# Image pixels laid side by side for TensorE's weight loads, and the heads' matrices moved into the first three image slots

**Trace summary.** The page is one execution under the profiler, slowest core; times in us unless marked ns, Lnnn a source line. Parts: engine busy times, 40 slices in busy tenths (PEclk is TensorE's granted clock), DMA queues, the critical chain, the costliest instruction groups (busy, mean ns, idle before and its releaser), DMA issues. The chain is left out here.

```text
span 1632.7 us, 35152 instructions
## 1 busy us (share of the span) xinstructions
PE 1466.0 (90%) x9238; PEld 1309.5 (80%) x9239; DVE 995.7 (61%) x3187; ACT 734.5 (45%) x1848; POOL 511.2 (31%) x554
## 2 busy tenths in 40 slices
PE   6699999399999999925999999995999999999997
PEld 4689999266666666625888989895999999999997
DVE  4454443366565556535676767765677777777775
ACT  3333433376666666512555555553333333333332
POOL 2233322026555555650000000000443344443432
PEclk9857767599989899956999999998999999999998
DMA  6457674564444444422333333332233333333331
GB/s 155 109 121 175 163 184 125 135 164 144 136 131 145 141 133 139 152 81 64 97 99 99 101 99 96 101 99 86 84 101 98 100 97 98 98 100 100 100 99 52
DMA packets 189257, 187.82 MB, mean 115 GB/s; under 512 B 26766, under 2 KB 180284, under 8 KB 189212
## 3 DMA queue, kind: packets, MB, share of 16 engines
q1 hardware_dynamic: 157788, 141.22, 30.2%
q0 software_dynamic: 19328, 37.51, 8.4%
q10 hardware_dynamic: 12096, 8.54, 2.1%
HBM read 105.43 MB, written 81.75 MB: 115 GB/s over the span
## 5 line engine op out<-in xcount | busy, mean ns | idle before, releaser
L1549 POOL DMA_INDIRECT yy<-ys,sluc x180 | 186.0, 1033 | 79.6 <-issue 42.9
L1573 ACT ACTIVATE sgs<-ps_g 128x512 f32<-128x512 f32 x135 | 80.6, 597 | 280.9 <-PE ps_u L42 280.9
L1545 POOL COPY sluc<-gidx 128x4 uint32 (+1 forms) x45 | 9.4, 209 | 600.9 <-DVE gidx L1597 409.9
L842 POOL DMA_INDIRECT xs<-x2r,slu x180 | 179.0, 995 | 55.4 <-issue 52.9
L1678 PE MATMUL ps_d<-late,ph 128*128 128x384 f32 x540 | 157.7, 360 | 1.8 <-DVE oo L1636 1.8
L42 PE MATMUL ps_g<-xah,late 128*128 128x256 f32 x540 | 142.7, 286 | 11.7 <-DVE xbh L1611 11.7
L42 PE MATMUL ps_u<-xah,late 128*128 128x256 f32 x540 | 141.6, 284 | 0.0
L42 PE MATMUL ps_img<-tokh,late 96*98 96x192 f32 x512 | 136.1, 361 | 5.7 <-DVE late L449 5.7
L1618 DVE TENSOR_TENSOR pm<-sgs,ps_u 128x512 f32<-128x512 f32 x135 | 92.8, 688 | 78.3 <-ACT sgs L1573 66.1
L1680 PE MATMUL ps_d<-late,pl 128*128 128x192 f32 x540 | 135.9, 252 | 0.0
L42 PEld LDWEIGHTS ps_img<-tokh,late 96*98 96x98 f32 x512 | 113.5, 266 | 6.1 <-DVE late L449 6.1
(11 more groups left out here) (307 smaller groups left out, 4326.2 us busy)
## 6 DMA issues: line engine op xcount, KB each, us to landing
xt<-xs SPq DMA_DIRECT2D x186, 96.0 KB, 1.9
ys<-y SPq DMA_DIRECT2D x186, 96.0 KB
img<-in_x SPq DMA_DIRECT2D x48, 196.0 KB
img<-in_x SPq DMA_DIRECT2D x48, 189.0 KB
h<-hbuf SPq DMA_DIRECT2D x45, 192.0 KB, 2.7
kqvo<-kqvo SPq DMA_DIRECT2D x45, 192.0 KB
h<-h2s SPq DMA_DIRECT2D x45, 192.0 KB, 2.4
h2c<-h SPq DMA_DIRECT2D x45, 192.0 KB, 2.3
```

Source lines behind the costliest of these rows:

```text
L842: nc.gpsimd.indirect_dma_start(scratch["xs"], bass.IndirectOffsetOnAxis(ap=slu[b][:, j:j + 1], axis=0), x2r[b][:, j // 2, :], None).then_i ...
L1545: nc.gpsimd.tensor_copy(slu[b][:, :], gidx[:, bass.ds(c, 1), :].rearrange("p c k -> p (c k)")).then_inc(s_slu, 1)
L1549: nc.gpsimd.indirect_dma_start(yy[b][:, j, :], None, scratch["ys"], bass.IndirectOffsetOnAxis(ap=slu[b][:, j:j + 1], axis=0)).then_inc(s_y ...
L1573: nc.scalar.activation(sg[m][:, :], ps_g[m][:, :], ACT.Silu).then_inc(s_sg, 1)
```

**Old kernel.**

| what | value |
|---|---|
| median time, and range | 1646.89 us (1645.19 to 1647.55) |
| the profiled execution: its own time, its span | 1634.52 us, 1632.7 us |
| TensorE matmul busy, over the span | 1466.0 us, 90% |
| VectorE, ScalarE, GpSimd busy | 995.7, 734.5, 511.2 us |
| 0 to 51.2 us (before the first image product): TensorE busy, DMA share | 29.89 us, 0.54 |
| 51.2 to 86.4 us (slots 0 to 2): TensorE busy, granted clock, DMA share | 31.11 us, 0.73, 0.68 |
| 86.4 to 291 us (slots 3 to 15): TensorE busy, granted clock, DMA share | 201.49 us, 0.70, 0.61 |
| 760 to 1136 us (`experts`): TensorE busy, granted clock, DMA share | 338.15 us, 0.99, 0.31 |

**Task.**

```python
def patchify(x):                      # (16, 3, 224, 224) -> (16, 196, 768)
    x = x.reshape(B, C, 14, 16, 14, 16).transpose(0, 2, 4, 3, 5, 1)
    return x.reshape(B, 196, 768)
h_img = einsum('bnp,pd->bnd', patchify(x), W) + b        # 192 columns
h_img = concatenate([cls, h_img], axis=1) + pos_embed
h_txt = rmsnorm(basin_coords[x_txt] @ proj_w.T) * norm_w
h = concatenate([h_img, h_txt], axis=1)                  # (16, 709, 192)
h = h + attn(layernorm(h), w_key, w_value, w_query, w_gate, w_out)
h = h + ffn(layernorm(h), router_w, w_gate, w_up, w_down, ws_gate, ws_up, ws_down, sg_w, sg_b)
```

**Change tried.** The leading part and the rest of an image are now stored pixel by pixel: only the 8 pixels of each patch row that the products use are taken (1568 instead of 3136 elements a partition), and the 98 patches of a weight load lie next to each other. The edges of the image buffers are no longer cleared. The first image is loaded ahead of the heads' weights. The transposes of `wo` and of the gate's weights and the 16 blocks of the heads' matrices move behind the image products of slots 0 (blocks 0 to 5), 1 (6 to 11) and 2 (12 to 15). Several buffers move (`tokh`, `tokl`, `x0s` into `late`; `h0` has its own). In `experts`, TensorE read two packed words of expert numbers at one place for every three steps; each is now read ahead of the stage that uses it.

```diff
         img = [sb(f"img{n}", [96, SIDE, SIDE * PX]) for n in range(2)]
-        wide = SIDE * SIDE * PX
-        imh, iml = ([W["late"][0:96, n * wide:(n + 1) * wide].rearrange("p (n w) -> p n w", n=SIDE) for n in (k, k + 2)]
+
+        wide = 8 * NPATCH
+        imh, iml = ([W["late"][0:96, n * wide:(n + 1) * wide].rearrange("p (j n) -> p j n", j=8) for n in (k, k + 2)]
                     for k in range(2))
...
-        x0h, x0l = (W["late"][:, 4 * wide + n * NB * P:4 * wide + (n + 1) * NB * P] for n in range(2))
-        x0s = sb("x0s", [P, NB * P], F32R)
+        x0h, x0l, x0s = (W["late"][:, 4 * wide + n * NB * P:4 * wide + (n + 1) * NB * P] for n in range(3))
+        used = 4 * wide + 3 * NB * P
+        tokh, tokl = (W["late"][0:96, used + n * 8 * D:used + (n + 1) * 8 * D] for n in range(2))
...
+        def pixels(c):
+
+            return img[c % 2][:, :, :].rearrange("p n w -> p (n w)").rearrange("p (n j) -> p j n", j=PX)[:, 0:8, :]
+
+
+        blocks = {0: range(0, 6), 1: range(6, 12), 2: range(12, 16)}
+
...
-            for w, name in ((wk, "L0_attn_w_key"), (wq, "L0_attn_w_query"), (wv, "L0_attn_w_value")):
-                sp.dma_start(w[:, :, :], I[name].rearrange("(m p) d -> p m d", p=P)).then_inc(s_w, 16)
-            sp.dma_start(wo[:, 0, :], I["L0_attn_w_out"][0:P, :]).then_inc(s_w, 16)
-            sp.dma_start(wo[0:DB, 1, :], I["L0_attn_w_out"][P:D, :]).then_inc(s_w, 16)
-            sp.dma_start(wgt[:, :], I["L0_attn_w_gate"]).then_inc(s_w, 16)
-            sp.wait_ge(s_edge, 1)
             images(0)
             sp.dma_start(bias_bc[:, :], I["L0_tok_b"].partition_broadcast(98)).then_inc(s_small, 16)
...
+            for w, name in ((wk, "L0_attn_w_key"), (wq, "L0_attn_w_query"), (wv, "L0_attn_w_value")):
+                sp.dma_start(w[:, :, :], I[name].rearrange("(m p) d -> p m d", p=P)).then_inc(s_w, 16)
+            sp.dma_start(wo[:, 0, :], I["L0_attn_w_out"][0:P, :]).then_inc(s_w, 16)
+            sp.dma_start(wo[0:DB, 1, :], I["L0_attn_w_out"][P:D, :]).then_inc(s_w, 16)
+            sp.dma_start(wgt[:, :], I["L0_attn_w_gate"]).then_inc(s_w, 16)
             images(1)
 
...
+                nc.scalar.activation(imh[c % 2], pixels(c), ACT.Copy).then_inc(s_imh, 1)
+
+            def block_lead(u):
+                at, bank = slice(u // 2 * 2 * D, (u // 2 + 1) * 2 * D), mat_bank[u % 4]
+                act.wait_ge(s_mat, u + 1)
+                if u % 2 == 0:
+                    nc.scalar.activation(mats[0][0][:, at], bank[:, 0:2 * D], ACT.Copy).then_inc(s_math, 1)
+                else:
+                    nc.scalar.activation(mats[1][0][0:DB, at], bank[0:DB, 0:2 * D], ACT.Copy)
+                    nc.scalar.activation(mats[1][0][DB:P, at], bank[0:DB, 0:2 * D], ACT.Copy).then_inc(s_math, 1)
+            image_lead(0)
...
+                if c == 0:
+                    act.wait_ge(s_wTp, 1)
+                    for n in range(2):
+                        nc.scalar.activation(woT[:, 2 * n:2 * n + 2, :], ps_tab[n][:, 0:2 * D].rearrange("p (m n) -> p m n", m=2), ACT.Copy).then_inc(s_woT, 1)
                 if c + 1 < B:
                     image_lead(c + 1)
+                for u in blocks.get(c, ()):
+                    block_lead(u)
...
-            nc.vector.memset(img[0][:, :, SIDE * PX - 8:SIDE * PX], 0.0)
-            nc.vector.memset(img[1][:, :, SIDE * PX - 8:SIDE * PX], 0.0).then_inc(s_edge, 1)
...
-                nc.vector.tensor_tensor(iml[c % 2], img[c % 2][:, :, :], imh[c % 2].bitcast(F32), ALU.subtract).then_inc(s_iml, 1)
+                nc.vector.tensor_tensor(iml[c % 2], pixels(c), imh[c % 2].bitcast(F32), ALU.subtract).then_inc(s_iml, 1)
...
+            def gate_weights():
+                dve.wait_ge(s_woT, 2)
+                a, b = ps_tab[1][:, 2 * D:2 * D + NH], ps_tab[1][0:DB, 2 * D + NH:2 * D + 2 * NH]
+                nc.vector.tensor_copy(wgh[0][:, :], a)
+                nc.vector.tensor_copy(wgh[1][0:DB, :], b)
+                nc.vector.tensor_copy(wgh[1][DB:P, :], b).then_inc(s_wg, 1)
+                dve.wait_ge(s_wg, 1)
+                nc.vector.tensor_tensor(wgl[0][:, :], a, wgh[0][:, :].bitcast(F32), ALU.subtract)
+                nc.vector.tensor_tensor(wgl[1][0:DB, :], b, wgh[1][0:DB, :].bitcast(F32), ALU.subtract)
+                nc.vector.tensor_tensor(wgl[1][DB:P, :], b, wgh[1][0:DB, :].bitcast(F32), ALU.subtract).then_inc(s_wg, 1)
+
+            def block_rest(u):
+                at, bank, (hi, lo) = slice(u // 2 * 2 * D, (u // 2 + 1) * 2 * D), mat_bank[u % 4], mats[u % 2]
+                dve.wait_ge(s_math, u + 1)
+                if u % 2 == 0:
+                    nc.vector.tensor_tensor(lo[:, at], bank[:, 0:2 * D], hi[:, at].bitcast(F32), ALU.subtract).then_inc(s_matl, 1)
+                else:
+                    nc.vector.tensor_tensor(lo[0:DB, at], bank[0:DB, 0:2 * D], hi[0:DB, at].bitcast(F32), ALU.subtract)
+                    nc.vector.tensor_tensor(lo[DB:P, at], bank[0:DB, 0:2 * D], hi[0:DB, at].bitcast(F32), ALU.subtract).then_inc(s_matl, 1)
             dve.wait_ge(s_posb, 1)
 
             for c in range(B):
+                if c == 0:
+                    gate_weights()
...
+                for u in blocks.get(c, ()):
+                    block_rest(u)
...
-            pe.wait_ge(s_w, 96)
...
-            for h in range(NH):
-                m, r = h // 2, slice(h % 2 * DK, (h % 2 + 1) * DK)
-                for blk, (a, b) in enumerate(((0, DA), (DA, D))):
-                    u = 2 * h + blk
-                    if u >= 4:
-                        pe.wait_ge(s_matl, u - 3)
-                    bank = mat_bank[u % 4]
-                    nc.tensor.matmul(bank[0:b - a, 0:D], wk[r, m, a:b], wq[r, m, :], start=True, stop=True)
-                    nc.tensor.matmul(bank[0:b - a, D:2 * D], wv[r, m, a:b], woT[r, m, :], start=True, stop=True).then_inc(s_mat, 1)
...
-                        pxh, pxl = (x[:, 7 * g:7 * g + 7, :].rearrange("p n (w j) -> p n w j", j=PX)[:, :, :, j] for x in (hi, lo))
+                        pxh, pxl = (x[:, j, 98 * g:98 * g + 98] for x in (hi, lo))
                         wh, wl = tokh[:, j * D:(j + 1) * D], tokl[:, j * D:(j + 1) * D]
                         last = mm(nc, ps_img[c % 2][0:98, g * D:(g + 1) * D], [(pxh, wh), (pxh, wl), (pxl, wh)], start=j == 0, stop=j == 7)
                 last.then_inc(s_pmm, 1)
+
+                if c == 0:
+                    pe.wait_ge(s_w, 96)
+                    for m in range(4):
+                        bank, x = ps_tab[m // 2], m % 2 * D
+                        nc.tensor.transpose(bank[:, x:x + DA], wo[:, 0, m * P:(m + 1) * P], ident[:, :])
+                        nc.tensor.transpose(bank[:, x + DA:x + D], wo[0:DB, 1, m * P:(m + 1) * P], ident[0:DB, 0:DB])
+                    nc.tensor.transpose(ps_tab[1][0:DA, 2 * D:2 * D + NH], wgt[:, 0:DA], ident[0:NH, 0:NH])
+                    nc.tensor.transpose(ps_tab[1][0:DB, 2 * D + NH:2 * D + 2 * NH], wgt[:, DA:D], ident[0:NH, 0:NH]).then_inc(s_wTp, 1)
+                    pe.wait_ge(s_wg, 2)
+                elif c in blocks:
+                    pe.wait_ge(s_tst, c)
+                for u in blocks.get(c, ()):
+                    m, r, (a, b) = u // 4, slice(u // 2 % 2 * DK, (u // 2 % 2 + 1) * DK), ((0, DA), (DA, D))[u % 2]
+                    if u >= 4:
+                        pe.wait_ge(s_matl, u - 3)
+                    bank = mat_bank[u % 4]
+                    nc.tensor.matmul(bank[0:b - a, 0:D], wk[r, m, a:b], wq[r, m, :], start=True, stop=True)
+                    nc.tensor.matmul(bank[0:b - a, D:2 * D], wv[r, m, a:b], woT[r, m, :], start=True, stop=True).then_inc(s_mat, 1)
+                if c in blocks:
+                    pe.wait_ge(s_matl, blocks[c].stop)
...
-            held = []
-            def load_experts(i):
-                held[:] = [pe.value_load(turn_e[0:1, use, bass.ds(i, 1)], min_val=0, max_val=NE ** TURN - 1) for use in range(2)]
+            held = {}
+            def load_experts(use, i):
+                held[use] = pe.value_load(turn_e[0:1, use, bass.ds(i, 1)], min_val=0, max_val=NE ** TURN - 1)
             def expert(b, a, use, lag):
                 field = 2 * ((b + lag) % TILE_RING) + a
                 return (held[use] >> (EBITS * field)) & (NE - 1)
             def gate_up(t, b, r):
-                if (b + GATE_UP) % TILE_RING == 0 or not held:
-                    load_experts(r + (b + GATE_UP) // TILE_RING)
+                if (b + GATE_UP) % TILE_RING == 0 or 0 not in held:
+                    load_experts(0, r + (b + GATE_UP) // TILE_RING)
                 at_gu = [expert(b, a, 0, GATE_UP) * (2 * HE) for a in range(2)]
                 pe.wait_ge(s_xl, pair_done(t))
                 pe.wait_ge(s_hm, pair_done(t - 1))
             def down(t, b, r):
-                if isinstance(t, int) and t == PAIRS - 1:
-                    load_experts((t + DOWN) // TILE_RING)
+                if (b + DOWN) % TILE_RING == 0 or 1 not in held:
```

(28 more changed lines are left out.)

**Outcome.** The kernel now needs 3.6% less time.

The changed kernel takes 1588.77 us (median of 4 runs, 1576.45 to 1605.06), against 1646.04 us for the kernel before, timed beside it: a ratio of 0.9642, 95% interval 0.9555 to 0.9728. One of its four runs, 1605.06 us, counts as slow, and the ratio and its interval leave it out. By the medians it is faster by 57.3 us, and the interval allows 45 to 73 us. The two profiled executions differ by 51.1 us (spans 1632.7 and 1581.6 us).

What follows compares the result with a forecast made beforehand. TensorE was taken as the limit in the image slots, with transfers then close. Gains of 47 us (slots 3 to 15), 10 us (start) and 9 us (expert reads) sum to 66 us, giving 1581 us, range 1556 to 1620.

Steps and rivals of the forecast that it cites:

- slots 3 to 15: Table stage: each slot falls from 14.51 us to 10.9 us, 3.6 us a slot, 47 us in all.
- the new start: First image product starts near 21 us instead of 51.26 us; heads' products return in slots 0 to 2; 10 us gained.
- the reads in the expert stage: Expert stage: the double read stops TensorE for 27.9 us in 30 places; apart, each half is partly hidden; 9 us gained.
- that step: Image product: weight loads picking every sixteenth element set the full-clock pace; side by side, 48 matmuls take 4.3 us, not 8.3.
- Denser work keeps the clock up: Table slots: the condition under which faster image products bring a slot to 10.5 us, before transfers are counted.
- strongest way to end slower: Clock stays at half, image products keep 0.17 us a matmul, other waits grow: about 1655 us; chance of slower 0.04.
- The transfers are the next limit: Table slots: 10.7 us of transfers a slot, bytes unchanged, come close to the 10.5 us slot; forecast 10.9 us.
- Less to split: Slots 0 to 2: less image data to split, counted with faster products in the 10 us expected there.

**Why the prediction was right, and where it was not.**

The forecast was 1581 us, a gain of 66 us: 47 us in slots 3 to 15, 10 us by the new start, 9 us by the reads in the expert stage. The kernel takes 1588.77 us, inside the range of 1556 to 1620.

**The main cause is the distance between the elements of a weight load.** With nothing but the layout changed in the kernel before it took 1594.6 us, 0.9662 of the time before (0.9616 to 0.9709). With everything of the change but the 98 elements of a load put 32 bytes apart, the image products took 9.2 us and the kernel 1643.7 us, 0.9978 of the time before (0.9938 to 1.0018). There were no more elements to split than in the changed kernel, and splitting an image was cheaper, 1.50 us on ScalarE instead of 2.92, so the gain does not come from the split. Side by side, an image product of 48 matmuls takes 4.5 us at the full clock, the 0.09 us a matmul that the forecast had read from the down products; before, it took 8.5 to 8.6 us.

**One proof of that step was misread.** The forecast took the pace of the first slot, 8.74 us for 50 matmuls from 51 to 60 us, as one at the full clock, because the clock column reads 1.00 there. The column also reads 1.00 over the image product of the changed kernel's slot 0, in its windows view:

```profile
21.56:29.66 8.10, 8.10 (x48) 8.10 (x49) 0.00 (x0) 0.00 (x0) 0.00 (x0) 1.00 1.08 191
```

There the weights lie side by side, and 48 matmuls still take 8.10 us, the pace that later slots show at 0.50 and not the 4.45 us that they show at 1.00. Busy transfers are not the reason: the 4.45 us were measured in slot 6 at a DMA share of 1.01. The text product of slot 0 is slow too, against that of slot 5:

```profile
46.06 1.65 PE L618 MATMUL ps_emb<-projT,basinT 64*128 64x192 f32 x8 [2.21 <-DVE gu_b_lo L479]
...
121.83 0.92 PE L618 MATMUL ps_emb<-projT,basinT 64*128 64x192 f32 x8
```

So the clock shown at the beginning of these traces cannot be taken as granted. The first record of the clock lies at 50.0 us in this trace and at 63.9 us in the kernel before, and the column reads 1.00 ahead of it; the 0.73 of the page before for 51.2 to 86.4 us is too high for the same reason. The forecast had compared two stretches at half the clock. The step held by other rows of the kernel before, in the windows view of slot 3:

```profile
88.50:90.50 2.00, 2.00 (x14) 2.00 (x13) 1.86 (x13) 2.00 (x1) 0.74 (x1) 1.00 0.00 0
91.50:94.50 3.00, 3.00 (x20) 3.00 (x19) 2.52 (x8) 0.00 (x0) 2.41 (x3) 0.50 0.09 8
```

In the first of these stretches a matmul started every 0.170 us, in the second every 0.173 us: twice the clock bought nothing, so at the full clock the loads set the pace. At half of it the layout has little to give: side by side a matmul still started every 0.167 us in slots 2 to 4 of the changed kernel.

**"Denser work keeps the clock up" failed in four slots.** The forecast gave each of slots 3 to 15 its 3.6 us. In slots 0, 2, 3 and 4 the image product still took 8.3 us; for slots 2 to 4 the clock on record in it is 0.50. A clock that stays at half was the forecast's strongest way to end slower, and in these slots it came true. From the text product of slot 2 to that of slot 4, two slots, the kernel gained 1.2 us instead of the 7.2 forecast. The eleven slots after that gained 3.9 us each, 43 us in all, at a clock that rose from 0.73 to 0.97. The image product alone shrank by 4.0 us there; the text and table products also ran faster, but what they saved, about 14 us in all, TensorE lost again in 14.6 us of waiting. The gain is above 3.6 us because the one slot of 14.51 us from which the forecast started was shorter than the mean of these eleven, 15.1 us. With 2.1 us behind the last text product, slots 3 to 15 together gave 46.4 us. That this came so near the forecast of 47 is luck: two sizes were wrong in opposite directions.

Why the clock stays low up to slot 4 stays open. The moved heads' products are not the whole reason: with the layout alone, where they stay ahead of slot 0, the image products of slots 0, 2 and 4 took 8.3 us as well. In these slots of the changed kernel the clock fell at 60.3 and 94.4 us, both times around the end of an idle stretch of TensorE, of 2.2 and 2.6 us; in the kernel before it also fell again and again from 117 to 284 us, where TensorE was busy throughout.

**The transfers are the next limit, nearly as forecast.** The forecast put the slot at 10.9 us, from 10.7 us of transfers; it is 11.2 us, at a DMA share of 0.82, which is 9.2 us of transfers. So the transfers do not fill the slot. With half of the bytes of later images left out, the slots took 10.0 us, and ScalarE's wait for images fell from 21.8 to 4.9 us. It is the landing of the next image that counts: ScalarE splits it ahead of its other work, and the copies of table products queue behind.

**The new start was oversized, 5.5 us against 10.** The first image product does start at 21.56 us, near the 21 us forecast. But the heads' products, most of the 29.9 us that TensorE worked ahead of it, only moved. "Less to split" saved almost nothing: half of the elements cost ScalarE 2.92 us instead of 2.81, and VectorE 2.87 instead of 3.42, because now one element in 16 is read; read in runs of 8 they cost 1.50 and 1.79 us. And in slots 0 and 2 the image product hardly got faster. With the layout alone in the kernel before, the table stage ended only 3 us later than in the changed kernel.

**The reads were undersized, 12.8 us against 9.** TensorE's idle time ahead of the gate-up products fell from 28.8 to 5.5 us, with 2.1 us ahead of the down products. That is 21 us less, and yet the stage is only 12.8 us shorter: the records of matmuls overlap, and idle time counts only the part of a delay that outlasts the record before. From start to start, the steps into the first gate-up matmul fell from 41.5 to 17.6 us over the stage, while the steps into the first down matmul, where the second read now stands, rose from 15.9 to 25.3 us. With the two reads put together again in the changed kernel the stage lasted 378.8 us instead of 366.5.

**What the sum could not see.** The three terms came to 64.7 us in the traces, against 66 forecast; here too the start and the reads missed in opposite directions. The profiled executions differ by only 51.1 us, first because the `tokens` stage, untouched by the change, lasted 403.6 us instead of 392.4, and then because the stretch ahead of it, from the last table product on, took 3.2 us more; the cause of that stays open. In six executions of the same code `tokens` lasted 392 to 419 us, as the granted clock fell from 0.89 to 0.82. What makes the clock fall in one execution and not in another stays open.

**What to carry to other kernels.**

Read the weight loads of a matmul as you would read a DMA: elements that lie apart can cost more than the columns, as they did here, and a pace that was the same at both clocks was the sign of it. Before you read a pace at a clock, see that the trace has a record of the clock there. Spread register reads of TensorE so that each has matmuls queued ahead of it, and judge them by the steps from start to start or by the length of the stage. Where a stage that nobody touched moves by more than the effect in question, compare the stages of the traces and not the totals.

**What the runs showed of the hardware that was not expected.**

- Weight loads of 98 elements that lie 32 bytes apart were no better than at 64 bytes: 9.2 us for 48 matmuls against 8.5 to 8.6 us, with 4.5 us side by side.
- ScalarE pays for distance too: 1568 elements took 1.50 us in runs of 8, and 2.92 us with 64 bytes from one to the next. VectorE took 1.79 and 2.87 us.
- Two register reads of TensorE at one place made the step into the next matmul 1.2 us instead of under 0.1 us. Apart, one step was about 0.45 us instead of under 0.1 us and the other about 0.45 us instead of 0.18 us, and the stage was 12.8 us shorter over 31 places.
- The clock column reads 1.00 up to the first record of the clock, 50.0 us into the changed kernel's trace, while the matmuls ran at the pace that later ones show at 0.50.
